# A selective scan with gates: one ring for softplus and decay, gates by tanh, the split on TensorE

## The edit

The decay is written in place over the softplus, in one ring `da` of 16 slots; the decay of a unit therefore waits for the square that reads the same slot. GpSimd squares two of eight units from group 5 on, three in groups 1 to 4; VectorE squares four units of group 0. Sigmoids become one pass of tanh, with the factors folded into VectorE's products. The split's subtractions are small matmuls (`take`) that add into PSUM, and VectorE makes the three copies. The normalisation of all but the first six steps is done by ScalarE. The base of a segment is multiplied once and copied to the second buffer by ScalarE. Matmuls on constants run at the start and six before the tail. The order of TensorE's work within a group is changed too, and the last four spreads of `y_tok` go to ScalarE.

```diff
-    DECAYS = 6
-    POOL_SQUARES = (0, 3, 7)
+    SLOTS = 2 * HG
-        d_sb = sb("d_sb", [P, HG, SEG])
-        a_sb = sb("a_sb", [P, DECAYS, SEG])
+        da = sb("da", [P, SLOTS, SEG])
...
+        def on_pool(G):
+            return (0, 4) if G == 0 else (1, 4, 6) if G <= STEPS else (1, 6)
+        def on_dve(G):
+            return (1, 2, 3, 5) if G == 0 else ()
...
             def softplus(U):
                 act.wait_ge(z_ready, U + 1)
-                if U >= HG:
-                    act.wait_ge(a_ready, U - HG + 1)
-                    if U % HG in POOL_SQUARES:
-                        act.wait_ge(b_pool, pool_squares(U - HG))
-                nc.scalar.activation(d_sb[:, U % HG, :], z_ps[:, U % 2, :], ACT.Softplus).then_inc(d_ready, 1)
+                if U >= SLOTS:
+                    act.wait_ge(h_ready, U - SLOTS + 1)
+                nc.scalar.activation(da[:, U % SLOTS, :], z_ps[:, U % 2, :], ACT.Softplus).then_inc(d_ready, 1)
...
             def decay(U):
                 act.wait_ge(d_ready, U + 1)
-                if U >= DECAYS:
-                    act.wait_ge(h_ready, U - DECAYS + 1)
-                nc.scalar.activation(a_sb[:, U % DECAYS, :], d_sb[:, U % HG, :], ACT.Exp, scale=a_t[:, h:h + 1]
+                if j in on_pool(G):
+                    act.wait_ge(b_pool, pool_squares(U))
+                elif j in on_dve(G):
+                    act.wait_ge(b_dve, dve_squares(U))
+                else:
+                    act.wait_ge(b_act, act_squares(U))
+                nc.scalar.activation(da[:, U % SLOTS, :], da[:, U % SLOTS, :], ACT.Exp, scale=a_t[:, h:h + 1]
                                      ).then_inc(a_ready, 1)
+            def base_copy(s, c):
+                act.wait_ge(base_ready, 2 * s + c + 1)
+                act.wait_ge(d_ready, H * s)
+                nc.scalar.activation(z_ps[:, 1, 512 * c:512 * c + 512], z_ps[:, 0, 512 * c:512 * c + 512], ACT.Copy
+                                     ).then_inc(base_copied, 1)
+            def p_norm(T):
...
+                for t in range(TT):
+                    ins = nc.scalar.activation(xn[:, t, :], xp[:, T % 2, t, :], ACT.Identity, bias=shift[:, q, t:t + 1],
+                                               scale=rstd[:, q, t:t + 1])
...
-                nc.scalar.activation(sg[:, :, :], m12[:, :, :], ACT.Softplus, scale=-1.0).then_inc(sp_done, 1)
-            def e_sigmoid(T):
-                act.wait_ge(sp_done, T + 1)
-                nc.scalar.activation(sg[:, :, :], sg[:, :, :], ACT.Exp, scale=-1.0).then_inc(sg_done, 1)
+                nc.scalar.activation(sg[:, :, :], m12[:, :, :], ACT.Tanh, scale=0.5).then_inc(sg_done, 1)
...
-                nc.vector.tensor_tensor(tt_f[:, :], m12[:, 0, :], sg[:, 0, :], ALU.mult).then_inc(silu_done, 1)
+                nc.vector.scalar_tensor_tensor(tt_f[:, :], sg[:, 0, :], 1.0, m12[:, 0, :], ALU.add, ALU.mult
+                                               ).then_inc(silu_done, 1)
...
-                nc.vector.tensor_tensor(dst, m, silu, ALU.mult).then_inc(prod_done, 1)
+                nc.vector.scalar_tensor_tensor(dst, m, 0.25, silu, ALU.mult, ALU.mult).then_inc(prod_done, 1)
...
+            def db_copy(T, proj):
+                return nc.vector.tensor_copy(dsp[:, T // STEPS % 2, cols_of(T)], proj[0:K3, 0:STEP])
+            def take(T, part, proj=m12[:, 0, :]):
+                pe.wait_ge((hi_done, mid_done)[part], T + 1)
+                nc.tensor.matmul(proj[0:K3, 0:STEP], less[:, part, :], dsp[:, T // STEPS % 2, cols_of(T)],
+                                 start=False, stop=True, skip_group_check=True).then_inc(less_ready, 1)
...
+            def keep_warm(dst, n):
+                for _ in range(n):
+                    nc.tensor.matmul(dst, ident, ident, start=True, stop=True)
+            pe.wait_ge(setup_v, marks["ones"])
+            for q in range(2 * SEG // P):
+                nc.tensor.matmul(z_ps[:, 1, P * (q % 8):P * (q % 8) + P], ones[:, :], ones[:, :], start=(q % 4 == 0),
+                                 stop=(q % 4 == 3), skip_group_check=True)
...
```

More of the change, by code:

```diff
@@ L100, in program @@
         wdb = sb("wdb", [P, 2, 3, H])
+        less = sb("less", [K3, 2, K3], BF16)
         wgn = sb("wgn", [P, 2, DM])
@@ L257, in _, with square @@
         def _(pool):
-            def square(U, behind):
+            def square(U, behind=None):
                 G, j = U // HG, U % HG
+                if j not in on_pool(G):
+                    return
                 pool.wait_ge(d_ready, U + 1)
@@ L285, in last_states @@
                 nc.gpsimd.tensor_copy(carry[:, HG * g:HG * g + HG], hs[:, G % 2, :, SEG - 1]).then_inc(carry_done, 1)
-            nc.gpsimd.memset(half[:, :], -0.5)
-            nc.gpsimd.memset(eps[:, :], LN_EPS).then_inc(setup_p, 1)
+            nc.gpsimd.memset(half[:, :], -0.5).then_inc(setup_p, 1)
             pool.wait_ge(setup_p, 1)
-            for T in range(STEPS + 1):
+            for T in range(EARLY):
                 p_rstd(T)
@@ L293, in _ @@
             nc.gpsimd.memset(c_seg[:, :, :, 1, :], 0.0).then_inc(setup_p, 1)
-            first, middle, late = POOL_SQUARES
-            square(first, None)
-            square(middle, None)
+            for j in range(HG):
+                square(j)
             for G in range(GROUPS):
+                U = HG * (G + 1)
                 if G > 0 and (G - 1) // STEPS % 2 == 0:
                     last_states(G - 1)
-                square(HG * G + late, HG * G + 1)
+                if G >= 5:
+                    pool.wait_ge(h_ready, HG * G + 2)
+                    e_out(G - 5)
                 if G + 1 < GROUPS:
[L302 to L308, removed]
+                    square(U + 1, HG * G + 3)
+                if G + 6 < GROUPS:
+                    p_rstd(G + 6)
+                if G + 1 < GROUPS:
+                    square(U + 4, HG * G + 5)
+                    square(U + 6, HG * G + 7)
             e_out(GROUPS - STEPS - 1)
@@ L435, in _ @@
                 for j in range(4):
[L436 to L438 removed]
+                    if j == 0:
+                        square(U)
+                    if j < 3:
                         square(U + j + 1)
+                    decay(U + j)
                 if U == 0:
[L441 to L443 removed]
@@ new lines, in _ @@
+                Tc, Tx, Te, i = G + 4, G + 6, G - STEPS, G - GROUPS + STEPS
+                if G + 1 < GROUPS:
+                    nc.scalar.preload_act_table_set("softplus")
+                    for j in range(HG):
+                        softplus(U + j)
+                    nc.scalar.preload_act_table_set("exp_and_others")
+                if EARLY <= Tc < GROUPS:
+                    p_c(Tc)
+                if i >= 0:
+                    l_tanh_ffn(i)
+                if G + 1 < GROUPS:
+                    square(U)
+                    square(U + 1)
+                    decay(U)
+                    square(U + 2)
+                    decay(U + 1)
@@ L494, in _ @@
+                if Te >= 0:
+                    e_tanh(Te)
+                if G + 1 < GROUPS:
+                    square(U + 3)
                     decay(U + 2)
+                if Tx < GROUPS:
+                    p_norm(Tx)
+                if G + 1 < GROUPS:
                     square(U + 4)
@@ L500, in _ @@
                     decay(U + 5)
+                if Tx < GROUPS:
+                    p_xnt(Tx)
+                if G + 1 < GROUPS:
+                    square(U + 7)
+                    decay(U + 6)
+                    decay(U + 7)
+                if i >= 0:
+                    l_tanh_gate(i)
+                if (G + 2) % STEPS == 0 and G + 2 < GROUPS:
+                    base_copy((G + 2) // STEPS, 0)
+                    base_copy((G + 2) // STEPS, 1)
+            act.wait_ge(h_ready, HG * LASTG)
+            for i in range(STEPS):
+                act.wait_ge(y_done, PARTS * LASTG + i // 2 + 1)
+                s = SEGS - 1
+                nc.scalar.activation(ys_last[i].rearrange("p (t h e) -> p t h e", t=TT, h=H),
+                                     y_tok[:, TT * i:TT * i + TT, H * (s % 2):H * (s % 2) + H, None]
+                                     .to_broadcast([P, TT, H, DM // H]), ACT.Copy).then_inc(ys_ready, 1)
         @block.vector
@@ L658, in _ @@
+            own(nc.vector.memset(ones[:, :], 1.0))
+            marks["ones"] = vs[0]
             p_stats(0)
-            p_norm(0)
+            p_vpe(0)
             p_stats(1)
+            p_vpe(1)
+            norm_first(0)
+            for r in range(2):
+                ins = nc.vector.tensor_scalar(less[:, r, :], ident[0:K3, 0:K3], cst[0:K3, C_KEEP + r:C_KEEP + r + 1], None,
+                                              ALU.mult)
+            p_stats(2)
+            p_vpe(2)
+            norm_first(1)
@@ L674, in _ @@
-            p_stats(STEPS)
-            p_norm(STEPS)
+            p_vpe(3)
+            norm_first(2)
+            p_hi(0, proj_first[0])
+            norm_first(3)
```

(194 more changed lines are left out.)

474 lines of the change are left out of this document (203 added, 271 removed).

## The program it belongs to

```python
xn = layernorm(x)                                  # x: 2 x 2048 x 256, no affine part
p = xn @ Wx                                        # B: 128 columns, C: 128, delta_bias: 32 (one per head)
gate = sigmoid(xn @ Wg + bg)
delta = softplus(delta_bias[..., :, None] + B[..., None, :])   # 32 heads x 128 states per token
h = exp(delta_t * A) * h + delta_t * delta_t       # scan over the 2048 tokens of each sequence
y = einsum('blhn,bln->blh', hs, C)
s = ((y[..., None] + xn_heads * Dp).reshape(b, l, 256) * gate) @ Wo
w = ternary(Wf) * mean(abs(Wf))                    # clip(round(.)) to -1, 0, 1
out = x + s * silu(xn @ w.T + bf)
```

## Baseline

| What | Before |
|---|---|
| time, median (three runs) | 554.84 us (554.81 to 561.96) |
| time of the profiled execution | 553.53 us |
| its span | 551.7 us |
| granted TensorE clock, mean | 0.81 |
| VectorE busy | 449.1 us (81%) |
| ScalarE busy | 441.9 us (80%) |
| TensorE busy | 414.4 us (75%) |
| GpSimd busy | 184.3 us (33%) |
| one square on GpSimd, mean of 48 | 2,540 ns |
| normalisation on VectorE (two halves per step), each | 404 ns |

### One profiled run, no edit

One profiled execution on the slowest core, in us unless ns is written; L12 is line 12 of the kernel. 1 busy time (PEld: TensorE's weight loads), 2 busy tenths in 40 slices (PEclk: granted clock), 3 DMA queues, 4 the chain that ended last, 5 costly groups with the idle time before them and its releaser, 6 DMA issues.

```text
span 551.7 us, 8290 instructions
## 1 busy us (share of the span) xinstructions
PE 414.4 (75%) x3211; PEld 244.2 (44%) x3211; DVE 449.1 (81%) x419; ACT 441.9 (80%) x482; POOL 184.3 (33%) x111
## 2 busy tenths in 40 slices
PE   3927656647767778879896778889897586879786
PEld 2504231404243444546272544546273454546466
DVE  5473489696978989897979989898998697979874
ACT  4399989888888989888798989897796979888400
POOL 2121314264453424241524445271424031212012
PEclk9977585757858896959787886969787899896979
DMA  5010000000000001001010100001010100101022
GB/s 170 33 57 2 19 1 0 20 0 21 2 20 1 19 2 39 20 19 40 1 59 0 51 8 19 21 0 40 0 39 1 39 2 7 34 0 40 0 97 95
DMA packets 14435, 14.34 MB, mean 26 GB/s; under 512 B 886, under 2 KB 14396, under 8 KB 14396
## 3 DMA queue, kind: packets, MB, share of 16 engines
q1 hardware_dynamic: 13424, 12.97, 7.4%
q10 hardware_dynamic: 972, 0.84, 0.5%
HBM read 9.62 MB, written 4.19 MB: 25 GB/s over the span
## 4 chain that ended last, share of the span: by engine, by line
PE 30%; ACT 26%; DVE 19%; issue 14%; POOL 9%; DMA 1%; ACTq 1%; DVEq 0%; SPq 0%; POOLq 0%
DVE hs L616 13%; ACT a_sb L339 8%; ACT hs L332 6%; POOL hs L266 6%; ACT d_sb L324 5%; PE y_ps L755 4%; PE z_ps L727 4%; PE z_ps L731 4%; PE m L792 3%; PE m L784 3%; PE m L826 2%; PE m L770 2%; POOL rstd L273 2%; DVE y_tok L601 1%; PE m L815 1%
## 5 line engine op out<-in xcount | busy, mean ns | idle before, releaser
L266 POOL TENSOR_TENSOR hs<-d_sb 128x1024 f32<-128x1024 f32 x48 | 121.7, 2540 | 208.5 <-ACT d_sb L324 143.4
L616 DVE TENSOR_TENSOR_SCAN hs<-a_sb,carry,hs 128x1024 f32<-128x1024 f32 x64 | 167.6, 2619 | 0.0
L339 ACT ACTIVATE a_sb<-d_sb,a_t 128x1024 f32<-128x1024 f32 x128 | 145.2, 1140 | 23.5 <-DVE hs L616 23.4
L731 PE MATMUL z_ps<-dsp,sel 96*128 96x512 bf16 x256 | 106.8, 536 | 70.6 <-ACT d_sb L324 69.9
L616 DVE TENSOR_TENSOR_SCAN hs<-a_sb,hs 128x1024 f32<-128x1024 f32 x64 | 155.1, 2437 | 3.3 <-ACT a_sb L339 3.1
L324 ACT ACTIVATE d_sb<-z_ps 128x1024 f32<-128x1024 f32 x128 | 124.5, 1028 | 16.8 <-PE z_ps L731 16.5
L332 ACT ACTIVATE hs<-d_sb 128x1024 f32<-128x1024 f32 x80 | 83.4, 1045 | 0.0
L731 PEld LDWEIGHTS z_ps<-dsp,sel 96*128 96x128 bf16 x256 | 16.9, 105 | 148.0 <-ACT d_sb L324 143.1
L755 PE MATMUL y_ps<-hs,c_seg 128*32 128x128 f32 x1984 | 66.1, 290 | 12.5 <-DVE hs L616 9.1
L755 PEld LDWEIGHTS y_ps<-hs,c_seg 128*32 128x32 f32 x1984 | 56.5, 116 | 22.3 <-DVE hs L616 13.1
L279 POOL TENSOR_TENSOR xe<-xe,prod 128x512 f32<-128x512 f32 x12 | 15.3, 1272 | 90.0 <-DVE hs L616 79.3
(11 more groups left out here) (118 smaller groups left out, 498.6 us busy)
## 6 DMA issues: line engine op xcount, KB each, us to landing
xp<-L_attn_x SPq DMA_DIRECT2D x14, 256.0 KB, 2.6
xe<-L_attn_x SPq DMA_DIRECT2D x14, 256.0 KB, 2.6
out<-xe SPq DMA_DIRECT2D x12, 256.0 KB, 2.1
hs<-L_attn_x SPq DMA_DIRECT2D x1, 1024.0 KB, 6.4
out<-hs SPq DMA_DIRECT2D x4, 256.0 KB, 2.1
wx<-L_attn_Wx SPq DMA_DIRECT2D x1, 288.0 KB, 6.1
yy<-L_ffn_weight ACTq DMA_DIRECT2D x1, 256.0 KB, 6.6
wgn<-L_attn_Wg ACTq DMA_DIRECT2D x1, 256.0 KB, 7.0
```

The source lines that it names most:

```text
L266: nc.gpsimd.tensor_tensor(hs[:, G % 2, j, :], d_sb[:, j, :], d_sb[:, j, :], ALU.mult).then_inc(b_pool, 1)
L339: nc.scalar.activation(a_sb[:, U % DECAYS, :], d_sb[:, U % HG, :], ACT.Exp, scale=a_t[:, h:h + 1]).then_inc(a_ready, 1)
L616: nc.vector.tensor_tensor_scan(hs[:, G % 2, j, :], a_sb[:, U % DECAYS, :], hs[:, G % 2, j, :], start, ALU.mult, ALU.add).then_inc(h_ready, 1)
L731: return nc.tensor.matmul(z_ps[:, U % 2, 512 * c:512 * c + 512], sel[0:K3, U % H, :], dsp[:, U // H % 2, 512 * c:512 * c + 512], start=Fal ...
```

## Measured

New time over old: 0.9325, so faster.

The changed kernel takes 516.23 us, the median of four runs (514.47 to 520.04), against 554.83 us, the median of four runs of the kernel before (553.26 to 561.96); the ratio to the kernel before is 0.9325, with a 95% interval of 0.927 to 0.938. That is 38.6 us less, and the predicted 514 us was 2 us off. The profiled execution took 514.47 us, and its span is 512.6 us.

A forecast was written before the change was run, and what follows sets the result against it. ScalarE and VectorE were taken to share the limit, with the gain in idle time: 555 - 23 (decay slots) - 6 (z) - 8 (start) - 4 (late gates and tail) = 514 us, range 494 to 535 us.

The forecast's parts named there:

- With 16 slots a decay no longer waits for a scan: minus 23.: ScalarE before the decays: idle 23.4 us for the slot of a scan six units back; in-place slots save 23 us.
- Units of z fed faster: minus 6.: ScalarE before softplus: idle 13.4 us for matmuls at a low clock; half of that wait goes, 6 us saved.
- The start: minus 8.: At the start ScalarE hands away four squares, the split and small copies, and matmuls begin at a higher clock: 8 us saved.
- Late gates and tail: minus 4.: VectorE's 10.2 us of idle time for the late gates, and the tail: 4 us saved, part of the 10.2.
- The work hardly shrinks.: ScalarE loses the second gate pass and split casts, gains a square in most groups and the normalisation, about 8 us.
- VectorE: even.: VectorE gives up the normalisation and two subtractions at 475 ns per step and gets three copies; taken as even.
- The way to end slower: Decays overwrite what GpSimd's square reads; some 32 waits of 2540 ns would add 81 us, 595 us; slower given 0.04.

## Afterwards

### Why the prediction was right, and which of its terms were not

**The main cause.** The kernel became faster mainly because ScalarE stopped waiting inside the groups, and much less because it had less to do. In groups 2 to 14 its idle time fell from 50.5 to 16.9 us, which is 33.5 of the 41.0 us by which this stretch became shorter; before and behind it nothing was gained (102.1 and 103.3 us, 50.0 and 50.7 us). With the rule put back that a decay waits for the scan six units earlier, and the last two decays of a group put back to the head of the next group's turn, the changed kernel took 538.4 us: 22.2 of the 38.6 us hang on the ring and on the order that it allows. With only the copy of the transposed step put back into a place where ScalarE waits 9.8 us for TensorE, it took 524.4 us, 8.2 us longer. The prediction had ScalarE and VectorE share the limit. In the changed kernel ScalarE sets the pace, as 12.7 us of work added to it cost 10.1 us.

**"With 16 slots a decay no longer waits for a scan: minus 23."** This step expected the whole wait before the decays to turn into time won. The wait went from 23.4 to 1.3 us, and the size is right within the changed kernel. As a term that can be added by itself it fails. Eight slots in the old kernel, with every engine's order as it was, removed the same wait and brought 2.5 us (ratio 0.9955, 0.992 to 0.9991): the idle time moved to the next waits in ScalarE's order, 11.1 to 25.8 us before the copy of the transposed step and 13.4 to 18.7 us before softplus. So the slots paid in the order of the changed kernel, and hardly at all in the old one.

**"Units of z fed faster: minus 6."** Half of ScalarE's wait before softplus was to go. This failed: the wait is 12.8 us, about what it was (13.4), although one matmul of z took 470 ns on average in place of 536 ns.

**What the sum left out, and luck.** The old kernel also waited 11.1 us for the transposes, and the sum did not have it. The change takes it to zero, because normalisation and transposes of a step now run in one group and its projections in the next, and the copy stands later. In the changed kernel a wait of 9.8 us at this copy cost 8.2 us. That 514 us came within 2 us of the measured time is therefore partly luck: 18 of the 41 us in the sum belong to terms that failed or that nothing shows (z, the start, the late gates), and this wait, which the sum did not have, helped to make up for them.

**"The start: minus 8."** ScalarE was to hand work away there, and the matmuls were to begin at a higher clock. The start did not become shorter. The first scan came 3.6 us later (36.2, before 32.6 us). It waited 1.01 us for ScalarE's first decay, which stood behind a wait of 5.79 us for the third and fourth units' z. With the matmuls of these units moved ahead of the transposes that wait went away, but the first scan came only 0.9 us earlier, now directly behind the three squares that VectorE had been given; the time showed no clear change (ratio 0.9296, interval 0.9226 to 0.9365). The granted clock up to the first scan was 1.00 before and 0.86 after, and from there to the first scan of group 2 0.64 and 0.63. ScalarE's first decay of group 2 did begin 4.3 us earlier (91.1, before 95.4 us); whether this shortened the kernel, no run shows.

**"Late gates and tail: minus 4."** VectorE's wait before the late gates fell from 10.2 to 2.5 us. The tail gained nothing: from the first scan of group 15 to the end the kernel takes 50.7 us, before 50.0. But the late gates begin in group 12, and groups 12 to 14 became 13.8 us shorter (97.2 to 83.4 us), 4.6 us each, against 2.7 us each in groups 2 to 11 (302.3 to 275.3 us). By an estimate from these figures some 5 to 6 us may belong to the late gates; no run takes them apart.

**"The work hardly shrinks."** Right for ScalarE: between its first decay of group 2 and its last decay it was busy 360.4 us before and 359.1 us after, while its idle time there fell from 53.7 to 16.9 us. One part of the change was mis-sized and even costs time: the normalisation takes 587 ns per half step on ScalarE, not the 404 ns of VectorE that the prediction's "about 8 us" fits. With it alone put back on VectorE, the kernel took 511.8 us, 4.5 us less, though the intervals of the two ratios touch. The removed second pass of the gates was counted as 11 passes of 1,057 ns; passes of that length added again, 12.7 us of work in all, cost 10.1 us.

**"VectorE: even."** It fell by 18.5 us in groups 2 to 14, of which 11.5 us is the spread of `y_tok`, 11 copies that took 15.9 us before and 4.4 us after. I find no sign that this set the time: in the old kernel, 11.9 us of fills added on VectorE in these groups left it at 554.9 us (ratio 0.9972, 0.9931 to 1.0013). That run is weak, as the copies beside the fills became 7.7 us shorter.

**The way to end slower: decays waiting for GpSimd's squares, 595 us.** It did not happen. All of ScalarE's idle time before the 118 decays of the middle, for whatever reason, is 1.3 us.

**What stays open.** Which wait set the pace of the old groups. Taking the slot wait away brought 2.5 us, moving the copy of the transposed step later made the kernel slower (586.0 us, and 564.8 us with eight slots), and work added to VectorE changed nothing. This fits a ring of waits through TensorE, ScalarE and VectorE, in which the wait taken from one place appears in another, but no run takes the old ring apart, and no run adds the new order of TensorE to the old kernel by itself. TensorE's granted clock in groups 2 to 14 also rose, from 0.82 to 0.86 of full speed; what part of the gain that is was not tried.

### What to carry to other kernels

The idle time that stands before an instruction tells where an engine stopped, not what is to be won there: take the wait out alone and see whether it comes back at the next one, as here, where freedom from the wait for a slot (23.4 us in the old kernel) was worth 2.5 us in the old order and 22 us in the new one. Before a wait is put into a sum, ask which wait comes next in that engine's order, and try by a run whether the two can go together: here, moving the instruction with the next wait made the old kernel slower. Once one engine is busy nearly all the time (ScalarE, 341.7 of 358.6 us), every microsecond moved onto it has its price, and work that another engine has room for should stay there.

### What was not expected of the hardware

A power of 128 x 2 values on GpSimd took 0.69 to 0.79 us at the start, while VectorE ran short instructions, and 3.00 to 5.58 us in the nine cases beside scans. Three lines of the timeline after, with one of 5.45 us:

```profile
310.02 5.45 POOL L273 TENSOR_TENSOR rstd<-vpe,half 128x2 f32<-128x2 f32 x1 [3.11 <-DVE vpe L512]
310.18 2.28 DVE L623 TENSOR_TENSOR_SCAN hs<-da,hs 128x1024 f32<-128x1024 f32 x1
...
312.70 2.28 DVE L623 TENSOR_TENSOR_SCAN hs<-da,hs 128x1024 f32<-128x1024 f32 x1
```

The power spans both scans and ends at 315.47 us; the instruction of VectorE that needs it starts at 315.51 us, so the long time is real. A scan does not hold the power up every time: in the old kernel it took 2.56 to 2.62 us in five cases beside a scan and 0.80 us in two. The other way round, VectorE's copy of 128 x 512 values took 2,046 to 2,052 ns in the seven cases in groups 2 to 14 of the old kernel where it met GpSimd's square, 394 to 398 ns in the other four, and 403 ns on average in the new kernel.

The Trainium skill, page SBUF — State Buffer, section Who interferes with whom, states that VectorE and GpSimd share one pair of ports as an exclusive lock, and that a VectorE instruction with two inputs in SBUF contends with a GpSimd instruction that reads SBUF. The trace agrees in kind, with the 5.45 us above for a scan of two inputs; which of the two was let in first is not shown here.
